# A mixture-of-experts block: expert weights loaded straight into place, and the routing tables built in two passes

**Profiler page.** One profiled execution on the slowest core, in us unless ns is written; L12 is line 12 of the kernel. 1 busy time (PEld: TensorE's weight loads), 2 busy tenths in 40 slices (PEclk: granted clock), 3 DMA queues, 4 the chain that ended last, 5 costly groups with the idle time before them and its releaser, 6 DMA issues.

```text
span 698.7 us, 14697 instructions
## 1 busy us (share of the span) xinstructions
PE 583.5 (84%) x5165; PEld 432.3 (62%) x5166; DVE 426.5 (61%) x966; ACT 346.5 (50%) x664; POOL 210.1 (30%) x204
## 2 busy tenths in 40 slices
PE   3776999989999999999999784304599999999992
PEld 1541365556666566665666563203499999999992
DVE  2467727755498553887687256799255555555551
ACT  2440167657666747567467854330144444444441
POOL 3000141003400016000022444471245555555542
PEclk9795599989999889999999986555699999999997
DMA  7039003500072100440310354340123333333321
GB/s 234 3 114 130 2 1 112 136 3 1 3 184 62 42 17 2 143 104 28 123 27 25 110 125 128 113 135 0 31 46 51 56 51 52 54 50 53 53 39 17
DMA packets 35163, 46.47 MB, mean 67 GB/s; under 512 B 7860, under 2 KB 29861, under 8 KB 35114
## 3 DMA queue, kind: packets, MB, share of 16 engines
q1 hardware_dynamic: 26720, 35.10, 19.1%
q0 software_dynamic: 8064, 9.64, 8.6%
q10 hardware_dynamic: 330, 1.07, 0.4%
HBM read 31.26 MB, written 14.19 MB: 65 GB/s over the span
## 4 chain that ended last, share of the span: by engine, by line
PE 61%; DVE 13%; SPq 9%; DMA 7%; ACT 5%; issue 4%; POOL 0%; ACTq 0%; DVEq 0%; POOLq 0%
PE rings L901 12%; PE psS L901 10%; PE psO L1123 9%; PE psO L1026 7%; SPq L613 6%; PE psS L1011 6%; PE rings L982 6%; PE rings L1109 4%; DMA parts_transposed<-partsT 2%; DVE mx L1260 2%; DMA out<-yb,row 2%; PE rings L1041 1%; SPq L620 1%; PE rings L906 1%; PE rings L933 1%
## 5 line engine op out<-in xcount | busy, mean ns | idle before, releaser
L824 ACT ACTIVATE pr<-psS 128x732 f32<-128x732 f32 x180 | 137.2, 782 | 63.5 <-PE psS L1011 61.5
L1260 DVE TENSOR_REDUCE mx<-rings 128x1 f32<-128x512 f32 x192 | 124.0, 682 | 52.6 <-PE rings L982 51.8
L982 PE MATMUL rings<-kst,qst 96*128 96x512 bf16 (+3 forms) x480 | 108.7, 330 | 13.4 <-DMA kst<-parts_transposed 11.2
L1011 PE MATMUL psS<-qst,kst 100*128 100x183 bf16 x720 | 88.3, 251 | 3.8 <-DMA qst<-mrow 3.5
L729 POOL DMA_INDIRECT out<-yb,row x42 | 66.4, 1582 | 69.7 <-ACT yb L877 56.4
L1026 PE MATMUL psO<-pr,val 128*32 128x183 f32 x1440 | 80.7, 336 | 3.1 <-ACT oT L832 2.7
L1123 PE MATMUL psO<-w,hTh 128*128 x252 | 80.9, 370 | 1.3 <-DVE hTl L1426 1.3
L1011 PEld LDWEIGHTS psS<-qst,kst 100*128 100x128 bf16 x720 | 59.8, 101 | 26.4 <-issue 8.1
L677 POOL CAST qk_parts<-qk 128x384 bf16<-128x384 f32 (+1 forms) x15 | 7.5, 501 | 222.5 <-ACT qk L795 143.9
L871 ACT ACTIVATE hTh<-rings 128x384 fp32r<-128x384 f32 x84 | 36.6, 489 | 75.9 <-PE rings L1109 75.9
L982 PEld LDWEIGHTS rings<-kst,qst 96*128 96x128 bf16 (+1 forms) x480 | 35.8, 102 | 52.9 <-DVE mx L1260 18.0
(11 more groups left out here) (174 smaller groups left out, 1140.6 us busy)
## 6 DMA issues: line engine op xcount, KB each, us to landing
stage<-in_w SPq DMA_DIRECT2D x10, 768.0 KB, 4.3
parts_transposed<-partsT SPq DMA_DIRECT2D x4, 1440.0 KB, 5.1
kst<-parts_transposed SPq DMA_DIRECT2D x72, 80.0 KB, 3.0
qst<-parts_transposed SPq DMA_DIRECT2D x72, 68.6 KB, 2.7
stage<-in_w SPq DMA_DIRECT2D x8, 384.0 KB, 5.4
rows<-in_txt SPq DMA_DIRECT2D x4, 384.0 KB, 7.3
out<-rows SPq DMA_DIRECT2D x16, 96.0 KB
normalised<-rows SPq DMA_DIRECT2D x16, 96.0 KB
```

The lines of the kernel that those rows point to most:

```text
L824: act.activation(pr[:, n % PB], psS[:, n % 2, :, 0:2 * QC], ACT.Exp, scale=HD ** -0.5).then_inc(s_exp, 1)
L982: ins = pe.matmul(bank(s + (0,))[r:r + n, c:c + k1 - k0], qst[sl][0:KQ, h, t * P:t * P + n], kst[sl][0:KQ, h, k0:k1], start=True, stop=True)
L1011: ins = pe.matmul(psS[:, n % 2, j // 2, (j % 2) * QC:(j % 2 + 1) * QC], kst[sl][0:KM, h, k * P:(k + 1) * P], qst[sl][0:KM, h, c * QC:(c + ...
L1260: ins = dve.tensor_reduce(mx[0:n, g % 2, t, j:j + 1], bank(s + (0,))[0:n, :], AX, ALU.max)
```

**Starting point.**

| what | value |
|---|---|
| median of 3 runs | 697.2 us (695.61 to 699.34) |
| the profiled execution | 700.95 us, span 698.7 us |
| busy over the span | PE 583.5, DVE 426.5, ACT 346.5, POOL 210.1 us |
| 380 to 400 us (end of the attention) | PE 16.36, DVE 4.92, ACT 17.98, POOL 7.57 us busy of 20; granted clock 0.91 |
| 420 to 440 us (merge and gates) | PE 10.81, DVE 10.73, ACT 8.94, POOL 7.42 us of 20; clock 0.67; DMA 162 GB/s at a share of 0.58 |
| 440 to 480 us (routing) | PE 3.15, DVE 35.99, ACT 9.79, POOL 23.12 us of 40; clock 0.50 |
| 520 to 530 us (experts) | PE 10.00, DVE 5.89, ACT 4.87, POOL 6.31 us of 10; clock 1.00 |

**Task.**

```python
h = concat([patch_tokens(x), txt], axis=1)                 # (4, 549, 192)
h = h + attention(layernorm(h))                            # 12 heads; local softmax plus softmax over 64 memory rows
toks = layernorm(h).reshape(-1, 192)                       # N = 2196 rows
weights, sel = top_k(softmax(toks @ router_w.T), 2)        # 2 of 8 experts per row
y_e = gelu(toks @ w1[e]) @ w2[e]                           # 192 -> 768 -> 192, for the chosen experts
out = h + sum over the two choices of weights * y_e        # float32 throughout
```

**Patch.** Weights: each expert has its three parts (first 128 rows of w1, last 64 rows of w1, w2) in one tensor, and a chunk is one part of one expert, 24 in all. A part lands by DMA where its low part will stand; ScalarE writes the high part from it, and GpSimd subtracts in place. The last 64 rows of w1 take two ScalarE copies. The first 11 parts (9,600 of 21,504 columns) are placed in the last sequence's attention; of the other 13, loads, copies and subtractions stand behind the merge and the gates in every engine's order.

Routing: running sums by scan instructions instead of doubling steps; tile and position by float rounding instead of integer shifts; one-hot tables in bf16, kept for all 40 groups of rows. A first pass over them gives the list of rows, which releases the gathers; a second pass with the same tables and three bf16 parts of the gates gives the gates, ahead of the first tile in TensorE's order.

```diff
-SW = 1536
+STEP = 1.5 * P * 2.0 ** 23
+SW = 1152
...
-def weight_chunks():
-    cuts = lambda n: [(c, min(SW, n - c)) for c in range(0, n, SW)]
-    return [(w, c, n) for w, total in (("w1a", NE * DFF), ("w1b", NE * DFF), ("w2", NE * FC * D))
-            for c, n in cuts(total)]
-CHUNKS = weight_chunks()
-EARLY = 4
+WEIGHTS = ("w1a", "w1b", "w2")
+CHUNKS = [(e, w) for e in range(NE) for w in WEIGHTS]
+A_HIGH, A_LOW, B_BOTH, W2 = 0, DFF, 2 * DFF, 3 * DFF
+EW = W2 + FC * 2 * D
+EARLY = 11
+EARLY_DFF = 3 * 3
...
-    w = list(range(EARLY))
-    early = [("wload", k) for k in w[:2]]
-    for k in w:
-        early += [("whi", k)] + ([("wload", k + 2)] if k + 2 in w else [])
-    early += [("wload", EARLY), ("wload", EARLY + 1)]
-    spread(weights, early, (NG - G) * units + 1, NG * units)
+    early = [("wload", k) for k in range(EARLY_DFF)] + [("whi", k) for k in range(EARLY_DFF)]
+    spread(weights, early, (NG - G) * units + 1, (NG - 1) * units)
+    spread(weights, [("wload", k) for k in range(EARLY_DFF, EARLY)] + [("whi", k) for k in range(EARLY_DFF, EARLY)],
+           (NG - 1) * units, NG * units - 4)
...
-    late = [[("whi", k)] + ([("wload", k + 2)] if k + 2 < len(CHUNKS) else []) for k in range(EARLY, len(CHUNKS))]
-    order += sum(late[0:2], []) + merge(B - 1) + sum(late[2:4], []) + gate(B - 1)
-    order += sum(late[4:5], []) + [("gates",)] + sum(late[5:], [])
+    order += merge(B - 1) + gate(B - 1) + [("gates",)] + [("wload", k) for k in range(EARLY, len(CHUNKS))]
+    order += [("whi", k) for k in range(EARLY, len(CHUNKS))]
...
-        with top("hot", [P, 2, HOTS, P], F32R) as hot, top("sel", [P, 2, HOTS, 3, SLOT_TILES], F32R) as sel:
+        with (top("first_slots", [P, 3 * 2 * 2 * P]), top("hot", [P, 2 * NT, P], BF16) as hot,
+              top("at", [P, 2 * NT, SLOT_TILES], BF16) as at, top("sel", [P, 2, HOTS, 3, SLOT_TILES], BF16) as sel):
...
             att = asb("att", [P, 2, D])
-        w1a = [sb("w1a_high", [P, NE * DFF], F32R), sb("w1a_low", [P, NE * DFF], F32R)]
-        w1b = sb("w1b", [P, NE * DFF], F32R)
-        w2 = sb("w2", [P, NE * FC, 2, D], F32R)
+        wts = sb("wts", [P, NE, EW], F32R)
...
+        def expert_part(k):
+            e, w = CHUNKS[k]
+            blocks = wts[:, e, W2:EW].rearrange("p (x l d) -> p x l d", l=2, d=D)
+            return {"w1a": (wts[:, e, A_HIGH:A_HIGH + DFF], wts[:, e, A_LOW:A_LOW + DFF]),
+                    "w1b": (wts[0:DL, e, B_BOTH:W2], wts[DL:P, e, B_BOTH:W2]),
+                    "w2": (blocks[:, :, 0, :], blocks[:, :, 1, :])}[w]
...
                 elif s[0] == "wload":
                     k = s[1]
-                    w, c, n = CHUNKS[k]
-                    if k >= 2:
-                        sp.wait_ge(s_wlo, k - 1)
+                    e, w = CHUNKS[k]
+                    if k == 0:
+                        sp.wait_ge(s_value, (B - 1) * G * NC * TT)
+                        split_done(sp, NT - 1, 1)
+                        sp.wait_ge(s_swap, 16 * B)
+                    elif k == EARLY_DFF:
+                        sp.wait_ge(s_att, (B - 1) * TT)
+                    elif k == EARLY:
+                        sp.wait_ge(s_value, B * G * NC * TT)
+                    elif k == 3 * (NE - 2) + 2:
+                        job_done(sp, ("attT", NT - 1, 0))
+                    raw = expert_part(k)
                     if w == "w1b":
-                        for half in range(2):
-                            sp.dma_start(stage[half * DL:(half + 1) * DL, k % 2, 0:n],
-                                         a["w1"][P:D, c:c + n]).then_inc(ld_w[k % 2], 16)
+                        for dst in raw:
+                            sp.dma_start(dst.bitcast(F32), a["w1"][P:D, e * DFF:(e + 1) * DFF]).then_inc(ld_w[e], 16)
+                    elif w == "w1a":
+                        sp.dma_start(raw[1].bitcast(F32), a["w1"][0:P, e * DFF:(e + 1) * DFF]).then_inc(ld_w[e], 16)
                     else:
-                        src = a["w1"][0:P, c:c + n] if w == "w1a" else a["w2"][:, c:c + n]
-                        sp.dma_start(stage[:, k % 2, 0:n], src).then_inc(ld_w[k % 2], 16)
+                        sp.dma_start(raw[1].bitcast(F32), a["w2"][:, e * FC * D:(e + 1) * FC * D].rearrange(
+                            "p (x d) -> p x d", d=D)).then_inc(ld_w2[e], 16)
...
+            def low_part(k):
+                e, w = CHUNKS[k]
+                high, low = expert_part(k)
+                pool.wait_ge(s_whi, k + 1)
+                if w == "w1b":
+                    high = stage[DL:P, e % 2, 0:DFF]
+                for x in range(3):
+                    part = slice(x * DFF // 3, (x + 1) * DFF // 3) if w != "w2" else slice(x * FC // 3, (x + 1) * FC // 3)
+                    at_part = (slice(None), part) if w != "w2" else (slice(None), part, slice(None))
+                    ins = pool.tensor_tensor(low[at_part], low[at_part].bitcast(F32), high[at_part], ALU.subtract)
+                ins.then_inc(s_wlo, 1)
+                pool.wait_ge(s_wlo, k + 1)
...
-                    w, c, n = CHUNKS[k]
...
-                        act.activation(w2[:, c // D:(c + n) // D, 0, :],
-                                       stage[:, k % 2, 0:n].rearrange("p (x d) -> p x d", d=D), ACT.Copy).then_inc(s_whi, 1)
+                    e, w = CHUNKS[k]
+                    high, low = expert_part(k)
+                    if w == "w1a":
+                        act.wait_ge(ld_w[e], 16 * 3)
+                    elif w == "w2":
+                        act.wait_ge(ld_w2[e], 16)
+                    if w == "w1b":
+                        if e >= 2:
+                            act.wait_ge(s_wlo, 3 * (e - 2) + 2)
+                        act.activation(stage[DL:P, e % 2, 0:DFF], low.bitcast(F32), ACT.Copy)
+                        act.activation(high, high.bitcast(F32), ACT.Copy).then_inc(s_whi, 1)
                     else:
-                        dst = w1a[0] if w == "w1a" else w1b
...
-            for c, m in enumerate((tri, ones)):
+            for c, (m, counted) in enumerate(((tri, both[:]), (ones, both[:].rearrange("p i e -> p e i")))):
                 job_free(pe, ("rank", c))
-                pe.matmul(bank(("rank", c))[:, 0:NT * NE], m, both[:].rearrange("p i e -> p (i e)"),
-                          start=True, stop=True).then_inc(s_ring, 1)
+                dst = bank(("rank", c))[:, 0:NT * NE].rearrange("p (x y) -> p x y", y=(NE, NT)[c])
+                pe.matmul(dst, m, counted, start=True, stop=True).then_inc(s_ring, 1)
             pe.wait_ge(s_keep, B * G * NC)
             for q in range(2 * NT // HOTS):
                 pe.wait_ge(s_onehot, q + 1)
                 for j in range(HOTS):
-                    ins = pe.matmul(psO[:, 0:3 * SLOT_TILES], hot[:, q % 2, j, :], sel[:, q % 2, j].rearrange("p c t -> p (c t)"),
+                    for x in range(2):
+                        ins = pe.matmul(psO[:, 0:SLOT_TILES], hot[:, q * HOTS + j, :], sel[:, q % 2, j, x, :],
+                                        start=(q + j + x == 0), stop=(q == 2 * NT // HOTS - 1 and j == HOTS - 1 and x == 1))
+                ins.then_inc(s_list, 1)
+            for q in range(2 * NT // HOTS):
+                pe.wait_ge(s_onehot, 2 * NT // HOTS + q + 1)
+                for j in range(HOTS):
+                    ins = pe.matmul(psO[:, SLOT_TILES:4 * SLOT_TILES], hot[:, q * HOTS + j, :],
+                                    sel[:, q % 2, j].rearrange("p c t -> p (c t)"),
                                     start=(q + j == 0), stop=(q == 2 * NT // HOTS - 1 and j == HOTS - 1))
                 ins.then_inc(s_list, 1)
...
             hidden_T(0, 0)
             up(1, 1, load_expert(1))
+            pe.wait_ge(s_gates, 1)
...
             dve.tensor_tensor(dd[:], m12[:, 1, :], m12[:, 0, :], ALU.subtract).then_inc(s_shift, 1)
+            dve.memset(one8[:], 1.0).then_inc(s_chain, 1)
+            steps[0] += 1
+            link(dve.memset(keep[:], 1.0))
+            dve.memset(keep[:, :, 0:1], 0.0).then_inc(s_chain, 1)
+            dve.tensor_copy(colb[:], cst[:, C_COL:C_COL + P]).then_inc(s_chain, 1)
+            dve.tensor_copy(taub[:], cst[:, C_TAU:C_TAU + SLOT_TILES]).then_inc(s_chain, 1)
+            steps[0] += 3
+            link(dve.tensor_copy(rowb[:].rearrange("p i w -> p (i w)"), cst[:, C_ROW:C_ROW + 2 * NT]))
             job_done(dve, ("rank", 0))
             job_done(dve, ("rank", 1))
             rank = bank(("rank", 0))[:, 0:NT * NE].rearrange("p (i e) -> p i e", e=NE)
-            total = bank(("rank", 1))[:, 0:NT * NE].rearrange("p (i e) -> p i e", e=NE)
-            link(dve.memset(pre[:, :, 0:1, :], 0.0))
-            link(dve.tensor_copy(pre[:, 0, 1:NT + 1, :], total))
-            cur, step = 0, 1
-            while step < NT:
-                dve.tensor_copy(pre[:, 1 - cur, 1:1 + step, :], pre[:, cur, 1:1 + step, :]).then_inc(s_chain, 1)
-                steps[0] += 1
```

(196 more changed lines are left out.)

8 lines of the change are left out of this document (2 added, 6 removed).

**Effect.** Faster: a run takes 0.5% less time than it did.

The changed kernel takes 693.4 us, median of 20 runs (688.48 to 697.14); the kernel before took 696.3 us beside it (20 runs). The ratio is 0.995, with a 95% interval of 0.993 to 0.997. The profiled execution took 696.07 us, span 694.3.

A forecast was written before the change was run, and what follows sets the result against it. VectorE's routing chain was taken to bound the stretch from last attention to first expert tile, with GpSimd's late weights taking over after the change. Sum: 697.2 - 11 - 8 + 3 = 681 us, between 670 and 692.

The forecast's parts named there:

- The gain ahead of the selection: Before the selection ends at 448.6 us: weight copies leaving the merge (2.7 us) and GpSimd conflicts (5 us) gain 8 us.
- The loss inside the last attention: In the last attention, where ScalarE is busy 18 of 20 us near its end: 3,456 more converted columns cost 3 us.
- The prediction's way to the other side: Last attention: ScalarE copies and GpSimd work hold it back over 15 us, late loads land late; about 702 us, slower 0.03.
- The faster routing: Selection to first gathered rows: scans and bf16 tables shorten 49 us to an estimated 25 for the list of rows.
- The second chain: After the selection: GpSimd's 13 late parts take some 34 us, then a gather; first tile about 38 us after, instead of 48.7.
- Start and gaps: In GpSimd's late chain after the selection: included in its some 34 us, beside 14 us for w2 and 15 for w1.
- The gather behind it all: Behind the late parts in GpSimd's order: the first gather adds another 3.8 us before the first tile.
- The second pass for the gates: After the list of rows: estimated 8 us, hidden behind the same late weights.

**Why the prediction was wrong.**

681 us were forecast, a gain of 16; 693.4 came, a gain of 3. The main cause is the late weight chain behind the selection, and above all what it lost to VectorE beside it: GpSimd's subtractions of the 13 late parts took 45.7 us there, 31.7 us when VectorE's table building was held back until they were done. They ended at 490.4 us, while routing and gates were finished at 482.4. With the late loads moved to the end of the attention and the conversions and subtractions spread over the merge and the gates, everything else as changed, the kernel took 678.9 us; with two thirds of the late subtractions left out, 674.2.

**The gain ahead of the selection: right.** The prediction put 2.7 us of weight copies and 5 us of conflicts with GpSimd on the path there. From the last attention copy to the selection's last step the time fell from 39.1 to 29.2 us, 9.9 us for 8. The copies left that chain, and the VectorE steps on it that had met GpSimd became 6.7 us shorter: two of the merge went from 2.4 to 0.7 us, three of the norm from 3.2 to 0.5, three of the selection from 3.4 to 1.0.

**The loss inside the last attention: it came, in the size forecast.** The prediction took 3 us off the gain for the additional conversions. The last attention copy started at 409.2 us, against 409.1 before, but the executions differ by several us ahead of the last sequence, and that hides the loss. From the last copy of the sequence before to the last copy of all it took 64.6 us before, 68.2 in the change and 68.3 to 68.5 in the four other kernels, which share its attention: 3.6 to 3.9 us more. No run leaves the additional conversions out, so they are the likely reason, not a shown one. The prediction's way to the other side, an attention held back by over 15 us with late loads behind it, came to no more than this and 2 to 3 us of the loads.

**The faster routing: right, but only alone.** The prediction gave the list of rows an estimated 25 us after the selection. With the late weights out of the way the list was done 24 us after the selection's last step starts (440.7 to 464.7 us); in the change, beside the subtractions, 32.4 us (438.5 to 470.9).

**The second chain: named, and mis-sized; this is the step that failed.** The prediction saw that GpSimd would take over, and priced its chain at "some 34" us with start and gaps, the first tile "about 38 us after the selection". The tile came 55 us after it. Of the 17 us between them, 14.0 are GpSimd waiting for VectorE and 2.7 the work itself, 29 us by the sum and 31.7 without the tables beside it: the change cuts w1 into pieces of 256 columns, at 0.72 us each, where the prediction priced 512 at 1.27. Start and gaps, put at 5 us, took 6.3: the first subtraction began 5.7 us after the selection's last step did, and 0.6 us lay between the subtractions. With the loads issued at the end of the attention instead of behind the second norm's stores it began after 2.3 us; with the loads as in the change, but the tables held back or two thirds of the subtractions left out, after 4.5 and 5.0, so 2 to 3 us of the start belong to the loads. The gather behind it all cost 3.3 us for 3.8. Each of these sizes is read from one trace of a kernel; the median lies 12 us above the forecast.

**Why it was mis-sized.** The prediction used the conflict of the two engines in one direction only. It had seen VectorE's selection slowed from 0.34 to 1.41 us by GpSimd, but took GpSimd's durations from subtractions that met short instructions, or none: in the kernel before the last subtraction began at 472.8 us and the first table at 475.3. The change moved the two onto each other. There they take turns, and the one on the path pays for most of both: from 445.2 to 464.4 us twelve table instructions, 12.0 us alone, and subtractions of an estimated 10 us, from their durations without the tables, together filled 19.2 us. The Trainium skill says so in "SBUF — State Buffer", section "Who interferes with whom": a VectorE instruction with two inputs in SBUF and a GpSimd instruction that reads SBUF exclude each other for a whole instruction, and whichever comes first holds up the other. The trace agrees: 31.7 us against 45.7 for GpSimd, 1.49 against 2.21 for a table, and reductions of one input (0.32 us in the selection of the kernel before, between slowed neighbours) unharmed. Casts were not spared, though they too have one input: one of 40 columns took 0.65 us in the change and 0.20 with the tables held back.

**The second pass for the gates: hidden, as forecast**, ending 11 us ahead of the first tile. It becomes the limit once the weights are out of the way: with the late parts ahead or mostly left out, the first tile follows the gates directly.

So the new routing is worth much, and its gain was eaten: from selection to first tile it took 31.7 us with the weights done beforehand, 49.2 before the change, and 55.3 in the change as made.

**What to carry to other kernels.**

Before moving work of GpSimd off VectorE's path, look at what VectorE will run at its new place: in these traces a stream of two-input VectorE instructions and one of GpSimd subtractions cost nearly the sum of their times alone, whichever was slowed. Price a moved chain from rows in which it met the neighbours that it will have, and give work with slack the place in which its neighbour is waiting for something else; here those were the merge and the gates, where the same 13 parts took 32.9 us of GpSimd and put the selection off by 6.6. Where executions differ ahead of a change, count each stretch from a mark of its own: by the span's clock a loss of almost 4 us could not be seen here. When a serial stretch is shortened, the chain that becomes the limit needs as careful a sum as the one that is removed.

**What was not expected of the hardware.**

The bf16 one-hot tables are no faster on VectorE than the old float32 ones: a comparison of 1,280 elements takes 1.49 us alone in both, and one of 420 takes 0.59 in both. The Trainium skill gives `tensor_tensor` in bf16 a doubled rate ("VectorE: DVE Perf Modes", section "The perf-mode tier table"), and asks in "What auto-detection actually checks" that every tensor be 16 bits wide with a step of one; here one operand repeats a value along its inner axis, and the trace shows the single rate. No run replaces that operand, so the reason is not shown. What bf16 brought was on TensorE: at the same granted clock of 0.50, the lower of its two levels, a matmul of the table took 0.31 us for 126 columns, against 0.42 before, and its weight load 0.15 us against 0.33.

Putting the two engines wholly one after the other, with VectorE idle for 29.3 us, cost only 4.7 us between the last attention copy and the first tile.
